# One PSUM bank for the gate and the up product while attention runs

## The chip, the core and the metric

The kernel runs on one core of a Trainium2 chip. The metric is the time of one execution on the device in microseconds (us); lower is better. A difference of 0.2% is about 4.4 us.

## What is computed

The reference normalises x (2 x 1024 tokens of 1024), runs causal attention with 32 query heads and 8 key/value heads on it, and beside it a gated feed-forward layer whose weights are stored as 4-bit numbers (2752 hidden columns), and joins the two. Cut to what matters here:

```python
xn = layernorm(x)
s = attention(xn, wq, wk, wv, wo)            # softmax(q k^T / sqrt(32)), causal, 64 heads in all (2 x 32)
w_gu = scale[g] * (nibble(qw_gu) - (zero[g] + 1))
gate, up = (xn @ w_gu)[..., :2752], (xn @ w_gu)[..., 2752:]
h = silu(gate) * up
f = h @ w_d                                  # w_d rebuilt from 4 bits in the same way
out = x + s * silu(f)
```

## The kernel before

Three stages run one after the other on TensorE: projections (to about 280 us), attention with the gate and up products woven in (`attend_and_expand`, about 280 to 1623 us, its attention part up to about 1385 us), and the down products with the end (`finish`). The change touches the middle one.

That stage is a loop of 88 steps plus two for draining. Each step has eight slots, `i` = 0 to 7, and each of the five engines runs its own queue through the same steps and slots. The queues are written out by hand: what stands where in a slot's code is the order on that engine, and semaphores join the engines.

In step `e` there are these pieces of work:
- One head of attention, in the first 64 steps. In slot `i` TensorE computes the scores of key block ORDER[i] (`scores`, line 1124, one or two matmuls into the two banks `sc_ps`), ScalarE takes their exponentials (`exps`, line 1232), and TensorE multiplies the head before with its values (`outputs`, the `o_ps` rows). A score matmul waits until the exponential two chunks earlier has freed its bank. `pe_maxima` (line 1080, all slots but 3 and 7) finds the maxima for a later head; VectorE reduces them.
- One unit of the feed-forward layer, in all 88 steps: 128 hidden columns for 512 tokens. `gate_up` (line 1183) issues 6 matmuls of 512 columns in each slot: slots 0 to 3 make the gate product, slots 4 to 7 the up product, 24 matmuls each. Four units, t = 0 to 3, share one tile of weights.
- What follows the unit: ScalarE reads the gate product and writes its SiLU to `h` (`gated` of ScalarE, line 1263, which increments `silu_done`); VectorE multiplies that by the up product (`gated` of VectorE, line 1454, which increments `h_done`); ScalarE and GpSimd split `h` into a high and a low half (`rounded`, `hidden`).
- The rebuilding of later weights from 4 bits (`pe_rebuild`, `sz_ps` rows; `dve_rebuild`; `act_high`, in the step code as `highs`; `pool_low`): one half in slots 1 and 5 of every step, and in steps with t = 2 or 3 one more in slots 3 and 7. Each rebuilding matmul waits until VectorE has finished the half before (`wf_done`).

SiLU and the exponential use different tables of ScalarE, so the compiled program has an `ACT_TABLE_LOAD` ahead of each SiLU and another ahead of the next exponential. The plain copies need none.

PSUM has eight banks. `gate_ps` and `up_ps` are one each, and the waits are these:

```python
if i == 0 and ...: pe.wait_ge(silu_done, e)          # gate bank read by ScalarE, one step ago
if i == ST // 2 and ...: pe.wait_ge(h_done, e)       # up bank read by VectorE, one step ago
```

SiLU stands in slot 4 of ScalarE's queue behind the exponentials of slot 4; VectorE's product stands at the head of slot 0 of the next step.

Of the kernel before, what the change touches and what calls it, by code (L numbers as in the profile page):

```python
# [22 lines left out]
ST = S // P  # L23
# [39 lines left out]
def at(m, u, off, unroll=2):  # L63

    k = u + off
    return m + k // unroll, k % unroll
# [715 lines left out]
def attend_and_expand(nc, ctx, small, last_high, drained, q_d, k_d, v_d, o_d, identb, maskb, qT, kT, qk_loaded, vn, v_loaded, probs, p_lo, o, o_stored,  # L782
# [5 lines left out]
    NH = B * HEADS  # L788
    R = 2 * REP
# [18 lines left out]
    with ExitStack() as mem:  # L808
# [6 lines left out]
        def bank(name, shape, dt):  # L815
            return mem.enter_context(nc.psum_tensor(name, shape, dt))
# [9 lines left out]
        o_ps = bank("o_ps", [P, BANK], F32)  # L826
        gu_ps = bank("gu_ps", [P, 2, BANK], F32)
        gate_ps, up_ps = gu_ps[:, 0, :], gu_ps[:, 1, :]
        sz_ps = bank("sz_ps", [P, 2, HALF], F32)

        ones_set = sem("ones_set_a")
# [26 lines left out]
        h_done = sem("h_done")  # L858
# [250 lines left out]
        def tensor(pe):  # L1109
            def scores(m, r, i):  # L1110
                if not exists(m, r):
                    return
                hd, u, q = head(m, r), r // REP, r % REP
                if i == 0 and r == 0 and isinstance(m, int) and m == 0:
                    pe.wait_ge(ones_set, 1)
                if i == 0 and r % 2 == 0:
                    pe.wait_ge(shift_loaded[r // 2 % 2], 64 * ((R // 4) * m + r // 4 + 1))
                for n, (t, c, e) in enumerate(SC):
                    if t != ORDER[i]:
                        continue  # L1120
                    if not isinstance(m, int) or NC * hd + n >= SC_BANKS:
                        pe.wait_ge(exp_done, NC * hd + n + 1 - SC_BANKS)
                    bank = sc_ps[n % SC_BANKS]
                    last = pe.matmul(bank[:, 0:e - c], kT[0:STACK + 1, u, t * P:(t + 1) * P],  # L1124
                                     qT[0:STACK + 1, u, q, c:e], start=True, stop=True)
                    last.then_inc(sc_ready, 1)

            def outputs(m, r, i):

                if not exists(m, r):  # L1130
                    return
                hd, u, k = head(m, r), r // REP, ORDER[i]
                if i == 0:
                    if r % REP == 0:
                        pe.wait_ge(v_loaded[u], 16 * (m + 1))
                    if not isinstance(m, int) or hd >= 1:
                        pe.wait_ge(o_copied, hd)
                n = [k in tiles for tiles in LOW].index(True)
                pe.wait_ge(lo_done, len(LOW) * hd + n + 1)
                for t in range(k, ST):  # L1140
                    q = slice(START[k] + t * P, START[k] + (t + 1) * P)
                    hi, lo = p_hi[:, r % 2, q], p_lo[:, r % 2, q]
                    c = (t - 1) % ST * VW
                    first, final = (i == 0 and t == k), (i == ST - 1 and t == ST - 1)
                    if t > 0:
                        pe.matmul(o_ps[:, c:c + VW], hi, vn[:, u, k, :], start=first, stop=False)  # L1146
                    else:
                        pe.matmul(o_ps[:, c:c + VH], hi, vn[:, u, k, 0:VH], start=first, stop=False)
                        pe.matmul(o_ps[:, c:c + HD], hi, vn[:, u, k, VH:VW], start=False, stop=False)
                    last = pe.matmul(o_ps[:, c:c + VH], lo, vn[:, u, k, 0:VH], start=False, stop=final)  # L1150
                last.then_inc(p_used, 1)

            def gate_up(m, r, i):

                if not unit(m, r):
                    return
                j, u, t = unit(m, r)
                w, e = tile_width(j), count(m, r)
                tokens = slice(t * BANK, (t + 1) * BANK)
                if i == 0 and t == 0:  # L1160
                    pe.wait_ge(lo_half, half_number(j - 1, "g", KT - 2) + 1)
                if i == 3 and t == 0:
                    pe.wait_ge(lo_half, half_number(j - 1, "g", KT - 1) + 1)
                if w < P:
                    to, done = ([gate_ps, up_ps][t % 2], gate_ready) if i < ST // 2 else (None, None)
                    if i == 0 and t == 0:
                        pe.wait_ge(silu_done, e)
                    if i == 0 and t >= 1:
                        pe.wait_ge(h_done, e - 1)
                elif i < ST // 2:  # L1170
                    to, done = gate_ps, gate_ready
                    if i == 0 and (not isinstance(e, int) or e >= 1):
                        pe.wait_ge(silu_done, e)
                else:
                    to, done = up_ps, up_ready
                    if i == ST // 2 and (not isinstance(e, int) or e >= 1):
                        pe.wait_ge(h_done, e)
                if to is None:
                    return
                cols = slice(0, P) if i < ST // 2 else slice(P, 2 * P)  # L1180
                for s in range(2 * (i % (ST // 2)), 2 * (i % (ST // 2)) + 2):
                    for k, (wp, xp) in enumerate([(0, 0), (0, 1), (1, 0)]):
                        last = pe.matmul(to[:, :], wg[:, u, wp, s, cols], xT[:, xp, s, tokens],  # L1183
                                         start=(s == 0 and k == 0), stop=(s == KT - 1 and k == 2))
                if i % (ST // 2) == ST // 2 - 1:
                    last.then_inc(done, 1)

            def step(m, r):
                for i in range(ST):
                    scores(m, r, i)  # L1190
                    for slot, kind, n, j, u, number, _ in halves(m, r):
                        if slot == i:
                            pe_rebuild(pe, kind, n, j, u, number)
                    if maxima_at(m, r, i):
                        pe_maxima(pe, *maxima_at(m, r, i))
                    if i == 1:
                        outputs(*at(m, r, -1, R), 0)
                    if i >= 1:
                        outputs(*at(m, r, -1, R), i)
                    gate_up(m, r, i)  # L1200

            steps(step)

# [18 lines left out]
        def scalar(act, tail):  # L1222
# [100 lines left out]
            def step(m, r):  # L1323
                for i in range(ST):
                    exps(m, r, i)
                    if i == 0:
                        copy_sums(*at(m, r, -2, R))
                    if i == 1:
                        highs(*at(m, r, -1, R), 7)
                    if i == 2:  # L1330
                        rounded(*at(m, r, -1, R))
                    if i in (3, 5, 7):
                        highs(m, r, i - 2)
                    if i == 4:
                        gated(m, r)
                    tables(m, r, i)
                    if count(m, r) == 0 and i == 0:
                        last_high(act)
                    if i in (3, 7):
                        tail(act, R * m + r, i // 4 + 1)  # L1340
                wo_high(m, r)
                tail(act, R * m + r, 0)
# [77 lines left out]
        def vector(dve, tail):  # L1420
# [22 lines left out]
            def gated(m, r):  # L1443
                if not unit(m, r):
                    return
                j, _, t = unit(m, r)
                wt, e, q = tile_width(j), count(m, r), r % 2
                if wt == P:
                    dve.wait_ge(up_ready, e + 1)
                    up = up_ps[:, :]  # L1450
                else:
                    up = (up_ps if t % 2 else gate_ps)[wt:2 * wt, :]
                dve.wait_ge(silu_done, e + 1)
                dve.scalar_tensor_tensor(h[0:wt, q, :], up, H_SCALE / W_SCALE, h[0:wt, q, :], ALU.mult, ALU.mult  # L1454
                                         ).then_inc(h_done, 1)
# [9 lines left out]

            def step(m, r):
                for i in range(ST):
                    if i == 0:
                        gated(*at(m, r, -1, R))
                    if maxima_at(m, r, i):  # L1470
                        dve_maxima(dve, *maxima_at(m, r, i))
                    for slot, kind, n, j, u, number, p in halves(m, r):
                        if slot == i:
                            dve_rebuild(dve, kind, n, j, u, number, p)
                    select(m, r, i)
                    if i in (2, 6):
                        tail(dve, R * m + r, i // 4 + 1)
# [984 lines left out]
```

## Time and profile before

| | |
|---|---|
| median of 3 runs | 2204.02 us (2204.00 to 2204.17) |
| the profiled execution | 2204.33 us, span 2202.6 us |
| mean granted clock of TensorE | 0.999 of full speed |
| TensorE (matmuls) busy | 2179.7 us, 99% of the span |
| VectorE busy | 1523.5 us, 69% |
| GpSimd busy | 1334.6 us, 61% |
| ScalarE busy | 1014.1 us, 46% |

Times of rows are microseconds from the start of the span, PE is TensorE, DVE is VectorE, ACT is ScalarE, POOL is GpSimd. A row that ends in brackets gives the idle time of its engine before it, and who ended that. Matmuls overlap in TensorE's pipeline, so the time that one takes up is read from the start of one group to the start of the next.

### The profile page before, as it was taken

What the parts mean: (1) busy time and instruction counts of PE and PEld (TensorE: products, weight loads), DVE (VectorE), ACT (ScalarE), POOL (GpSimd) and SP (SyncE); (2) the same over time, 40 slices, a digit from 0 to 9 for tenths busy, and PEclk for the clock granted to TensorE, in tenths of its full rate; (3) what the DMA queues carried; (4) which work ended last, traced back from release to release, by engine and by line L of the source; (5) the groups of instructions that cost most, each with busy time, mean ns of one, the idle gap of its engine ahead of it and who ended that gap; (6) DMA issues with size and microseconds to landing.
All of it is one profiled execution on the core that took longest, in us unless ns stands there. A gap on an engine that the chain in (4) does not pass through costs nothing.

```text
span 2202.6 us, 39253 instructions
## 1 busy us (share of the span) xinstructions
PE 2179.7 (99%) x14856; PEld 1106.4 (50%) x14856; DVE 1523.5 (69%) x2272; ACT 1014.1 (46%) x1918; POOL 1334.6 (61%) x1398
## 2 busy tenths in 40 slices
PE   7999999999999999999999999999999999999998
PEld 4555545555555555555555555444444444444443
DVE  5677767777777777777777773377858865555564
ACT  4333156666666666666666667344322221111211
POOL 4855588788878887888878888367620013332332
PEclk9999999999999999999999999999999999999999
DMA  6344212433243332333333333455359874333332
GB/s 206 99 109 101 48 33 59 74 64 59 63 76 76 68 51 71 71 73 69 59 66 66 74 52 61 72 164 172 101 163 327 277 262 149 110 110 110 110 116 89
DMA packets 296128, 230.01 MB, mean 104 GB/s; under 512 B 191664, under 2 KB 260782, under 8 KB 292868
## 3 DMA queue, kind: packets, MB, share of 16 engines
q1 hardware_dynamic: 295940, 227.51, 39.9%
q8 instruction: 117, 1.92, 0.4%
q14 instruction: 71, 0.58, 0.1%
HBM read 136.54 MB, written 90.78 MB: 103 GB/s over the span
## 4 chain that ended last, share of the span: by engine, by line
PE 97%; DVE 1%; ACT 1%; issue 1%; POOL 0%; DMA 0%; DVEq 0%; ACTq 0%; POOLq 0%
PE gu_ps L1183 39%; PE out_ps L1897 9%; PE qk_ps L726 9%; PE out_ps L1877 8%; PE mx_ps L1080 6%; PE sc_ps L1124 6%; PE dn_ps L1886 5%; PE dn_ps L1897 4%; PE o_ps L1146 4%; PE v_ps L709 2%; PE o_ps L1150 2%; PE sz_ps L1093 2%; PE sz_ps L1098 1%; PE tr_ps L695 1%; PE dn_ps L1889 1%
## 5 line engine op out<-in xcount | busy, mean ns | idle before, releaser
L1183 PE MATMUL gu_ps<-xT,wg 128*128 128x512 f16 x4128 | 983.7, 378 | 0.4 <-DVE h L1454 0.4
L1518 POOL TENSOR_TENSOR room<-room 128x1152 f16<-128x1152 f32 x256 | 539.2, 2106 | 40.7 <-ACT room L1232 27.8
L1183 PEld LDWEIGHTS gu_ps<-xT,wg 128*128 128x128 f16 x4128 | 367.7, 97 | 377.6 <-DVE h L1454 0.9
L1232 ACT ACTIVATE room<-sc_ps 128x512 f32<-128x512 f32 (+3 forms) x768 | 349.0, 489 | 369.1 <-PE sc_ps L1124 365.4
L2244 POOL TENSOR_TENSOR xT<-arena,xT 128x1024 f16<-128x1024 f32 x40 | 85.1, 2129 | 411.1 <-ACT xT L2012 411.1
L1513 POOL TENSOR_SCALAR_AFFINE_SELECT room<-room 128x128 f32<-128x128 f32 x512 | 143.8, 296 | 140.8 <-ACT room L1232 140.8
L1361 DVE TENSOR_REDUCE part<-mx_ps 128x2 f16<-128x1024 f32 x128 | 157.0, 1227 | 100.3 <-PE mx_ps L1080 100.2
L1361 DVE TENSOR_REDUCE shift<-mx_ps 128x2 f16<-128x1024 f32 (+3 forms) x256 | 212.8, 831 | 8.8
L726 PE MATMUL qk_ps<-xT,w 128*128 128x512 f16 x960 | 212.8, 379 | 0.0
L1124 PE MATMUL sc_ps<-arena 97*128 97x512 f16 (+3 forms) x768 | 209.7, 327 | 2.3 <-ACT room L1232 2.1
L1146 PE MATMUL o_ps<-arena,room 128*128 128x65 f16 x2240 | 191.1, 191 | 0.0
L1080 PE MATMUL mx_ps<-arena 96*128 96x512 f16 (+3 forms) x768 | 188.0, 325 | 0.6 <-DVE shift L1361 0.6
L1150 PE MATMUL o_ps<-arena,room 128*128 128x33 f16 x2304 | 184.0, 178 | 0.0
L1146 PEld LDWEIGHTS o_ps<-arena,room 128*128 128x128 bf16 x2240 | 160.7, 97 | 32.4
L1150 PEld LDWEIGHTS o_ps<-arena,room 128*128 128x128 f16 x2304 | 148.6, 96 | 37.6
L1877 PE MATMUL out_ps<-room,arena 128*128 128x512 f16 x768 | 165.9, 379 | 0.0
L1356 DVE TENSOR_TENSOR mx_ps<-mx_ps,maskb 128x256 f32<-128x256 f32 x256 | 109.8, 429 | 79.7 <-PE mx_ps L1080 75.2
L726 PEld LDWEIGHTS qk_ps<-xT,w 128*128 128x128 f16 x960 | 93.4, 98 | 107.9 <-issue 0.3
L2012 ACT ACTIVATE xT<-arena 128x1024 f16<-128x1024 f32 x40 | 42.3, 1057 | 224.9 <-DVE arena L2145 221.1
L1492 POOL TENSOR_TENSOR wg<-wf,wg 128x256 f16<-128x256 f32 (+1 forms) x176 | 125.7, 714 | 24.4 <-ACT wg L1208 24.3
L1532 POOL TENSOR_TENSOR hT<-h,hT 128x512 f16<-128x512 f32 (+1 forms) x88 | 104.4, 1186 | 57.1 <-ACT hT L1273 57.1
L1124 PEld LDWEIGHTS sc_ps<-arena 97*128 97x128 f16 x768 | 75.3, 98 | 104.9 <-ACT room L1232 22.0
(181 smaller groups left out, 3203.1 us busy)
## 6 DMA issues: line engine op xcount, KB each, us to landing
hidden_scratch<-hT SPq DMA_DIRECT2D x84, 256.0 KB, 3.0
o_scratch<-room SPq DMA_DIRECT2D x64, 260.0 KB, 9.7
room<-o_scratch SPq DMA_DIRECT2D x16, 1040.0 KB, 7.7
hT_in<-hidden_scratch SPq DMA_DIRECT2D x11, 1344.0 KB, 7.5
arena<-q_scratch SPq DMA_DIRECT2D x48, 256.0 KB, 3.8
stock<-in_qw_d SPq DMA_DIRECT2D x42, 256.0 KB
down_scratch<-wd SPq DMA_DIRECT2D x84, 128.0 KB, 2.8
xin<-in_x SPq DMA_DIRECT2D x16, 512.0 KB, 4.6
```

The costliest lines, as they stand in the source:

```text
L726: last = pe.matmul(qk_ps[bank_of(e)][:, :], w[:, wp, s, j * P:(j + 1) * P], xT[:, xp, s, tc * BANK:(tc + 1) * BANK], start=(s == 0 and k = ...
L1080: last = pe.matmul(mx_ps[:, e, 0:end - first], qT[0:STACK, u, q + e, t * P:(t + 1) * P], kT[0:STACK, u, first:end], start=True, stop=True)
L1124: last = pe.matmul(bank[:, 0:e - c], kT[0:STACK + 1, u, t * P:(t + 1) * P], qT[0:STACK + 1, u, q, c:e], start=True, stop=True)
L1146: pe.matmul(o_ps[:, c:c + VW], hi, vn[:, u, k, :], start=first, stop=False)
L1150: last = pe.matmul(o_ps[:, c:c + VH], lo, vn[:, u, k, 0:VH], start=False, stop=final)
L1183: last = pe.matmul(to[:, :], wg[:, u, wp, s, cols], xT[:, xp, s, tokens], start=(s == 0 and k == 0), stop=(s == KT - 1 and k == 2))
L1232: act.activation(probs[:, r % 2, START[t] + c:START[t] + e], sc_ps[n % SC_BANKS][:, 0:e - c], ACT.Exp, scale=float(1.0 / np.sqrt(HD))).the ...
L1361: dve.tensor_reduce(to, banks[:, :, 0:width], AX_X, ALU.max, negate=True).then_inc(mx_taken, 1)
L1513: pool.affine_select(out=block, in_=block, pattern=[[1, P]], compare_op=ALU.is_ge, fill=0.0, base=0, channel_multiplier=-1).then_inc(causa ...
L1518: pool.tensor_tensor(p_lo[:, r % 2, c], probs[:, r % 2, c], p_hi[:, r % 2, c], ALU.subtract).then_inc(lo_done, 1)
L1877: last = pe.matmul(out_ps[u][:, cols], aT[:, u, xp, s, :], w[:, wp, s, cols], start=(s == 0 and k == 0), stop=(s == KT - 1 and k == 2))
L1897: last = pe.matmul(to, stationary(hp, i), blocks[kind][:, wp, i, :], start=(first and i == 0 and k == 0), stop=(final and i == PAIRS - 1 a ...
```

## The change

While attention runs (units before number 64 = NH), the up product goes into the gate product's bank; afterwards each has its own bank as before. Two waits follow from that: slot 4's matmuls wait for the SiLU of the same unit (`silu_done` at `e + 1`), and slot 0's wait for VectorE's product of the unit before (`h_done` at `e`). Three pieces of work change their place, in all 88 steps: TensorE's `gate_up` of slots 3 and 7 goes ahead of the scores, rebuilding and outputs of its slot; ScalarE's `gated` goes from slot 4 to slot 3, behind that slot's exponentials; VectorE's `gated` goes from slot 0 of the next step to slot 7, ahead of the rest. The bank `up_ps` is given no other use.

```diff
+        SHARED = NH
+
+        def up_bank(e):
+
+            return gate_ps if e < SHARED else up_ps
...
                 elif i < ST // 2:
                     to, done = gate_ps, gate_ready
-                    if i == 0 and (not isinstance(e, int) or e >= 1):
+                    if i == 0 and e >= 1:
                         pe.wait_ge(silu_done, e)
+                    if i == 0 and 1 <= e <= SHARED:
+                        pe.wait_ge(h_done, e)
                 else:
-                    to, done = up_ps, up_ready
-                    if i == ST // 2 and (not isinstance(e, int) or e >= 1):
+                    to, done = up_bank(e), up_ready
+                    if i == ST // 2 and e < SHARED:
+                        pe.wait_ge(silu_done, e + 1)
+                    if i == ST // 2 and e > SHARED:
                         pe.wait_ge(h_done, e)
...
                 for i in range(ST):
+                    if i in (3, 7):
+                        gate_up(m, r, i)
                     scores(m, r, i)
...
-                    gate_up(m, r, i)
+                    if i not in (3, 7):
+                        gate_up(m, r, i)
...
                     exps(m, r, i)
+                    if i == 3:
+                        gated(m, r)
...
-                    if i == 4:
-                        gated(m, r)
...
-                    up = up_ps[:, :]
+                    up = up_bank(e)
...
-                    if i == 0:
-                        gated(*at(m, r, -1, R))
+                    if i == 7:
+                        gated(m, r)
```

On TensorE, from slot 2 to slot 5 of a step with t = 0, before (`gu_ps` is the unit's product, `sc_ps` the scores, `mx_ps` the maxima, `o_ps` the outputs):

```order
L1183 MATMUL gu_ps<-xT,wg 128x512 x6
L1124 MATMUL sc_ps<-arena 128x384
L1124 MATMUL sc_ps<-arena 128x512
L1146 MATMUL o_ps<-arena,room 128x65
...
L1183 MATMUL gu_ps<-xT,wg 128x512 x6
L1124 MATMUL sc_ps<-arena 128x384
L1080 MATMUL mx_ps<-arena 128x384 x2
...
L1183 MATMUL gu_ps<-xT,wg 128x512 x6
L1124 MATMUL sc_ps<-arena 128x256
L1124 MATMUL sc_ps<-arena 128x512
```

The same place of the changed kernel:

```order
L1192 MATMUL gu_ps<-xT,wg 128x512 x12
L1129 MATMUL sc_ps<-arena 128x384
L1129 MATMUL sc_ps<-arena 128x512
L1151 MATMUL o_ps<-arena,room 128x65
...
L1129 MATMUL sc_ps<-arena 128x384
L1085 MATMUL mx_ps<-arena 128x384 x2
...
L1192 MATMUL gu_ps<-xT,wg 128x512 x6
L1129 MATMUL sc_ps<-arena 128x256
L1129 MATMUL sc_ps<-arena 128x512
```

The last six matmuls of the gate product now stand ahead of the scores of slot 3 (384 and 512 columns), and between them and the first six of the up product only scores, maxima and outputs are left.

On ScalarE, from slot 3 to slot 5 of a step with t = 1, before (`room<-sc_ps` are the exponentials, `h<-gu_ps` the SiLU, `wg` and `stock` copies for the rebuilding):

```order
L1232 ACTIVATE room<-sc_ps 128x384
L1232 ACTIVATE room<-sc_ps 128x512
L1208 ACTIVATE wg<-wf 128x256
L1279 ACTIVATE stock<-stock 72x256
L1280 ACTIVATE stock<-stock 72x256
L1232 ACTIVATE room<-sc_ps 128x384
L1263 ACT_TABLE_LOAD
L1263 ACTIVATE h<-gu_ps 128x512
L1232 ACT_TABLE_LOAD
L1232 ACTIVATE room<-sc_ps 128x256
L1232 ACTIVATE room<-sc_ps 128x512 x2
```

The same place of the changed kernel:

```order
L1244 ACTIVATE room<-sc_ps 128x384
L1244 ACTIVATE room<-sc_ps 128x512
L1275 ACT_TABLE_LOAD
L1275 ACTIVATE h<-gu_ps 128x512
L1220 ACTIVATE wg<-wf 128x256
L1291 ACTIVATE stock<-stock 72x256
L1292 ACTIVATE stock<-stock 72x256
L1244 ACT_TABLE_LOAD
L1244 ACTIVATE room<-sc_ps 128x384
L1244 ACTIVATE room<-sc_ps 128x256
L1244 ACTIVATE room<-sc_ps 128x512 x2
```

The load and the SiLU moved up behind slot 3's exponentials, ahead of the copies; the second load still stands ahead of the next exponential, which is now slot 4's.

On VectorE, the end of a step with t = 2 after attention, before (`wf` ends a rebuilding, `h<-gu_ps` is the product with the up half, the `arena` and `room` rows with 512 or 1024 columns belong to the later stage):

```order
L2093 TENSOR_TENSOR arena<-arena 128x512
L1394 TENSOR_SCALAR stock<-stock,lanes 128x256
L1399 TENSOR_TENSOR stock<-stock,sz_ps 128x256
L1403 SCALAR_TENSOR_TENSOR wf<-stock,sz_ps 128x256
L1463 SCALAR_TENSOR_TENSOR room<-room 128x1024
L1454 SCALAR_TENSOR_TENSOR h<-gu_ps,h 128x512
```

The same place of the changed kernel:

```order
L2105 TENSOR_TENSOR arena<-arena 128x512
L1466 SCALAR_TENSOR_TENSOR h<-gu_ps,h 128x512
L1406 TENSOR_SCALAR stock<-stock,lanes 128x256
L1411 TENSOR_TENSOR stock<-stock,sz_ps 128x256
L1415 SCALAR_TENSOR_TENSOR wf<-stock,sz_ps 128x256
L1475 SCALAR_TENSOR_TENSOR room<-room 128x1024
```

The product with the up half now stands ahead of slot 7's rebuilding, where it stood behind it.

## Rows read from the trace of the kernel before

**Rows 1.** The page's first line: the span.

```profile
span 2202.6 us, 39253 instructions
```

**Rows 2.** Busy us by stage: width, PE, PEld, DVE, ACT, POOL; granted clock, DMA.

```profile
280.00:1385.00 1105.00, 1102.34 (x9490) 588.55 (x9489) 822.52 (x1309) 716.79 (x1463) 901.51 (x1070) 1.00 0.34 64
1385.00:1623.00 238.00, 237.43 (x1124) 108.72 (x1122) 154.47 (x260) 82.22 (x168) 138.05 (x132) 1.00 0.50 135
```

**Rows 3.** Waits of TensorE, 280 to 1385 us: total us, times, longest us.

```profile
PE sc_ps L1124 <- ACT room L1232: 2.1, 4, 0.6
```

**Rows 4.** Timeline of TensorE, slots 3 and 4 of one attention step (start us, us).

```profile
806.69 0.55 PE L1124 MATMUL sc_ps<-arena 97*128 97x384 f16 x2
...
807.68 1.46 PE L1183 MATMUL gu_ps<-xT,wg 128*128 128x512 f16 x6
808.98 0.33 PE L1124 MATMUL sc_ps<-arena 97*128 97x384 f16 x1
...
809.64 1.46 PE L1183 MATMUL gu_ps<-xT,wg 128*128 128x512 f16 x6
810.93 0.49 PE L1124 MATMUL sc_ps<-arena 97*128 97x256 f16 x2
```

**Rows 5.** Timeline of ScalarE, the same slots.

```profile
807.12 0.98 ACT L1232 ACTIVATE room<-sc_ps 128x384 f32<-128x384 f32 x2 [0.75 <-PE sc_ps L1124]
...
809.40 0.49 ACT L1232 ACTIVATE room<-sc_ps 128x384 f32<-128x384 f32 x1 [1.00 <-PE sc_ps L1124]
809.91 1.28 ACT L1263 ACT_TABLE_LOAD   x1
811.20 0.60 ACT L1263 ACTIVATE h<-gu_ps 128x512 f32<-128x512 f32 x1
811.82 1.28 ACT L1232 ACT_TABLE_LOAD   x1
```

**Rows 6.** Timeline of ScalarE, copies behind slot 3's exps in two other steps.

```profile
313.90 0.42 ACT L1208 ACTIVATE wg<-wf 128x256 f16<-128x256 f32 x1
314.20 0.41 ACT L1279 ACTIVATE stock<-stock 72x256 f32<-72x256 f32 x1
314.51 0.41 ACT L1280 ACTIVATE stock<-stock 72x256 bf16<-72x256 f32 x1
...
825.62 0.53 ACT L1297 ACTIVATE stock<-stock 8x128 bf16<-8x128 uint8 x2
```

**Rows 7.** Timeline of TensorE, then VectorE, from slot 7 into slot 0.

```profile
815.52 0.44 PE L1124 MATMUL sc_ps<-arena 97*128 97x128 f16 x2
...
816.29 1.46 PE L1183 MATMUL gu_ps<-xT,wg 128*128 128x512 f16 x6
817.59 0.22 PE L1124 MATMUL sc_ps<-arena 97*128 97x128 f16 x1
...
818.08 1.46 PE L1183 MATMUL gu_ps<-xT,wg 128*128 128x512 f16 x6
...
817.79 0.69 DVE L1454 SCALAR_TENSOR_TENSOR h<-gu_ps,h 128x512 f32<-128x512 f32 x1 [0.34 <-PE gu_ps L1183]
```

**Rows 8.** Timeline of TensorE, then VectorE, after attention.

```profile
1464.12 0.44 PE L1093 MATMUL sz_ps<-stock,sel_gu 72*128 72x512 bf16 x1 [0.16 <-DVE wf L1403]
...
1462.39 0.76 DVE L1394 TENSOR_SCALAR stock<-stock,lanes 128x256 uint32<-128x256 uint32 x1
...
1463.64 0.42 DVE L1403 SCALAR_TENSOR_TENSOR wf<-stock,sz_ps 128x256 f32<-128x256 f32 x1
...
1469.40 0.68 DVE L1454 SCALAR_TENSOR_TENSOR h<-gu_ps,h 128x512 f32<-128x512 f32 x1
```

**Rows 9.** The chain's longest pieces, and the span's last window.

```profile
16.68 7.47 PE v_ps L709 x48
27.45 5.24 PE v_ps L709 x48
...
2196.00:2203.00 7.00, 0.58 (x3) 0.09 (x1) 3.27 (x5) 0.63 (x1) 0.00 (x0) 0.70 0.20 75
```

## The prediction

> **What bounds the kernel now.** I read the span first [rows 1], then the busy time by stage, then what TensorE waits for, then the timelines of the slots that the change touches. The stage windows are to show which engine sets the pace: from 280 to 1385 us, where attention runs, TensorE is busy 1102.3 of 1105 us, GpSimd 901.5, VectorE 822.5 and ScalarE 716.8; from 1385 to 1623 us TensorE has 237.4 of 238 [rows 2]. Both stretches are bound by TensorE's own work. The list of its waits in the first is to show that nothing is left to absorb a new one: its largest entry is 2.1 us in 4 waits, score matmuls behind an exponential [rows 3]. So the change can win about 2 us at most there, since it removes no TensorE work, and every wait it adds for TensorE goes into the time in full.
>
> **What the change adds.** Four places have to be costed: slot 4 now waits for the unit's own SiLU, slot 0 for VectorE's product, ScalarE's table loads stand elsewhere, and the order after attention is another.
>
> *Slot 4 and the SiLU.* Let T be the moment at which the gate product's last matmul group ends and the scores of slot 3 start. TensorE's path from T to slot 4's up product is scores, rebuilding and outputs of slot 3, then scores, maxima and outputs of slot 4. In a step with t = 2 the first part takes 806.69 to 807.68 = 0.99 us and the second 808.98 to 809.64 = 0.66 us, without the gate matmuls that stood between them [rows 4]: TensorE is ready at T + 1.65. Six matmuls of 512 columns take 1.29 us [rows 4], 0.215 each, so a step without slot 3's rebuilding is 0.22 shorter, and a step with odd t, whose maxima there are two of 512 columns in place of 384, 0.11 longer: T + 1.43, 1.54, 1.65 and 1.76 for t = 0 to 3.
>
> ScalarE's path from T: the first exponential of slot 3 starts 0.43 after its scores (806.69 to 807.12), the two take 0.98, the load follows 0.02 behind an exponential (809.40 + 0.49 to 809.91) and takes 1.28, the SiLU follows 0.01 later and takes 0.60 [rows 4, 5]. The SiLU ends at T + 3.32. For the way to TensorE I take 0.06, what a TensorE matmul needed behind VectorE (1463.64 + 0.42 to 1464.12) [rows 8]. So the up product can start at T + 3.38, and TensorE waits 1.95, 1.84, 1.73 and 1.62 us, 7.14 over four steps. Before, the same load and SiLU lay beside the gate and up products in different banks, with a whole step to go.
>
> *The load back.* Behind the SiLU stand a copy, the second load and then slot 4's exponential, which frees the bank for the second score matmul of slot 5. From the SiLU's end: copy 0.31 (start to start, 313.90 to 314.20) [rows 6], 0.02, load 1.28, 0.01, exponential 0.49, 0.06 to TensorE [rows 5, 8] = 2.17. TensorE gets there after 0.06 + 1.29 for the up matmuls + 0.11 for slot 5's first scores of 256 columns = 1.46 [rows 4]. A second wait of 0.71. With t = 1 two more copies stand ahead of the load (314.32 to 314.92, 0.60 more), with t = 3 two short ones of 0.53 together, some 0.42 more [rows 6]: waits of 0.71, 1.31, 0.71 and 1.13, together 3.86. In the kernel before, slot 4's exponential stood ahead of both loads, which covered this.
>
> Both waits together are 7.14 + 3.86 = 11.0 us in four steps, and 16 times that in the 64 steps with attention: 176 us. After the second wait the next scores need only exponentials that are then done, and VectorE and GpSimd have more time per step, not less.
>
> *Slot 0 and VectorE.* Let U be the end of slot 7's up product. VectorE starts its product 0.20 after such an end (817.59 to 817.79) and takes 0.69; with 0.06 the bank is free at U + 0.95. TensorE has 815.52 to 816.29 = 0.77 of scores, rebuilding and outputs and 817.59 to 818.08 = 0.49 of scores and maxima ahead of it [rows 7]: U + 1.26, or about U + 0.94 where the rebuilding is absent and the maxima have 384 columns. I cost it at nothing. The cover is this TensorE work, and if VectorE came late by more than 0.3 us, each further 0.1 us would cost 6.4 us over 64 steps.
>
> *After attention.* Units have two banks again, but the new places remain. With t = 2 or 3, slot 7's rebuilding is issued behind the up product, and the next one, in slot 1, stands only one group of six behind it: ready at U + 0.22 + 1.29 = U + 1.51, where two groups lay between before. VectorE has first the product (from U + 0.20, 0.68 long), then the rebuilding's three operations, 1462.39 to 1464.06 = 1.67 [rows 8], then 0.06: U + 2.61. TensorE waits 1.10 us. Of such steps that are followed by a rebuilding in slot 1 there are nine among units 64 to 87: 10 us. During attention slot 1's rebuilding stands behind outputs, scores and maxima too, and is covered. Slot 3's rebuilding of 0.5 + 0.9 us just fits ahead of slot 5's; I leave it at nothing.
>
> **The sum.** 176 + 10 - 2 (the old score waits) = 184 us on the profiled execution of 2204.3 us, whose span is 2202.6: 2388 us. The median of the runs, 2204.02, is 0.3 us lower, which changes nothing. The least known term is the two waits per step. The way from ScalarE to TensorE may be 0.20, as from TensorE to VectorE [rows 7], in place of 0.06, and copies and exponentials may overlap the loads by some 0.3 us; 0.3 us either way on 128 waits is 38 us, so 2350 to 2426 with everything else as worked out.
>
> **The rivals.**
>
> *TensorE's clock falls in the new gaps.* The granted clock reads 1.00 (2.4 GHz) throughout both stretches [rows 2], with no gap there of the size of the new ones. In the last window TensorE is busy for 0.58 us, then idle, and the mean clock is 0.70 [rows 9], so some 4 of those 7 us were at 1.2 GHz: it fell about 2 us after the work ended. A step would have gaps of 1.7 and 0.9 us with 1.3 us of matmuls between. Against it: some 16 us of unbroken matmuls surround them. What coming back costs is read at the start, where 48 matmuls took 7.47 us and the same 48 later 5.24 [rows 9]: 2.23 us, and if that came in each of 64 steps, 143 us, 2531; in a third of them 2436. The Trainium skill's "TensorE: Matmul & The Clock Gate", section "HAM oscillation — how this bites in real kernels", says that waits repeated in each turn of a loop can throttle the clock again in each turn; no stretch of this trace has such a loop.
>
> *VectorE is late at slot 7.* If it were one rebuilding (1.67 us) [rows 8] behind at U in the 32 steps with t = 2 or 3, slot 0 would wait 1.67 - 0.31 more in each: 44 us, 2432. Against it, its product now stands ahead of slot 7's rebuilding, and it is idle a quarter of the stage [rows 2].
>
> *The second wait is not there*, if slot 4's exponential comes 0.7 us sooner than worked out: 16 x 3.86 = 62 us less, 2326. Nothing in the rows gives those 0.7 us.
>
> *A switch of tables costs more than the load.* A drain of ScalarE with each load would lengthen both waits. The rows speak against it: 0.02 us ahead of the load and 0.01 behind it [rows 5]. The Trainium skill's "ScalarE: Activation LUTs", section "What ACT_TABLE_LOAD costs", counts a drain of about 1.38 us with each load of about 1.28; by it the estimate is two times 1.38 in 64 steps more, 2565. The trace agrees on the load alone.
>
> *Not slower: TensorE is not what sets the pace*, and its new gaps are taken out of others, 2204. This decides only where other waits shrink by as much as the new ones add; the stretch holds 1105 - 1102.3 = 2.7 us of idle time [rows 2], against 176 of new waits. It would need the profile's busy time of TensorE to hide waits, and the six-matmul groups follow each other at 0.215 us per matmul, as in slots where nothing could be waited for.
>
> **How the numbers follow.** My forecast, 2388 us, gets 66 in 100; the clock 17, VectorE late 5, no second wait 7, the drain 2, not slower 3. A range of 2340 to 2470 takes in the bounds of the waits, VectorE late and the clock falling in up to about half of the steps; it leaves out the last three rivals and the upper part of the clock's, some 18 in 100. A change of 0.2%, 4.4 us, is about what a measurement of this kernel can tell from none; faster than that gets 0.01, within it 0.02, slower 0.97.
>
> **What would show it.** In the profile after, TensorE's largest wait should be the up product behind ScalarE's SiLU, 64 times, some 114 us in all; the next the scores behind the exponential, some 60 us and 64 times, longest with t = 1; then some 10 us of rebuilding matmuls behind `wf` after 1560 us. Waits behind `h_done` should be near nothing. The stretch of attention should grow by some 174 us and TensorE's busy time should stay at 2180 us with a granted clock near 1.00. If TensorE's busy time grows by more than about 20 us, the clock has fallen; if the wait for the SiLU is under 1.3 us per step, ScalarE's path was taken too long.

## The result and the profile after

| | before | after |
|---|---|---|
| median of the runs, us | 2204.01 | 2414.62 (2413.5 to 2416.6, 4 runs) |
| ratio, 95% interval | | 1.0957 [1.0938, 1.0976] |
| span of the profiled execution, us | 2202.6 | 2414.9 |
| TensorE busy, us | 2179.7 | 2239.1 |
| mean granted clock of TensorE | 0.999 | 0.988 |

The changed kernel is 210 us slower, 9.6%. The prediction was 2388 us, with a range of 2340 to 2470. One execution of `rebuild_first` (8119 us) and one of `rebuild_first_filled` (9814 us) lie far from all others of their kernels and are left out below. First lines of the page of after, then the shares of the chain that ended last:

```profile
span 2414.9 us, 39301 instructions
...
PE 2239.1 (93%) x14856; PEld 1121.0 (46%) x14856; DVE 1467.7 (61%) x2272; ACT 1010.7 (42%) x1918; POOL 1337.5 (55%) x1398
...
PE 79%; ACT 11%; DVE 6%; issue 3%; POOL 0%; DMA 0%; ACTq 0%; DVEq 0%; POOLq 0%
```

TensorE was busy for 99% of the span and is now for 93%; ScalarE has come into the chain with 11%. What TensorE waits for, by the list of waits of after (engine, line, waited for: us in total, times, longest):

```profile
PE gu_ps L1192 <- ACT h L1275: 98.2, 64, 1.9
PE sc_ps L1129 <- ACT room L1244: 39.7, 51, 1.1
PE mx_ps L1085 <- DVE shift L1373: 8.9, 32, 0.4
...
PE sz_ps L1098 <- DVE wf L1415: 5.6, 13, 0.9
...
PE sz_ps L1103 <- DVE wf L1415: 2.1, 2, 1.0
```

[rows 3] had one such entry, of 2.1 us. The first line is the up product behind the SiLU, once in each of the 64 steps; the second the scores of slot 5 behind slot 4's exponential. The two engines in one such step, TensorE first (the output matmuls are left out):

```profile
901.79 0.54 PE L1129 MATMUL sc_ps<-arena 97*128 97x384 f16 x2
902.17 0.38 PE L1103 MATMUL sz_ps<-szd,stock 85*128 85x512 bf16 x1
...
902.95 0.49 PE L1085 MATMUL mx_ps<-arena 96*128 96x384 f16 x2
...
905.16 1.47 PE L1192 MATMUL gu_ps<-xT,wg 128*128 128x512 f16 x6 [1.56 <-ACT h L1275]
906.47 0.27 PE L1129 MATMUL sc_ps<-arena 97*128 97x256 f16 x1
907.27 0.39 PE L1129 MATMUL sc_ps<-arena 97*128 97x512 f16 x1 [0.53 <-ACT room L1244]
```

```profile
902.22 0.98 ACT L1244 ACTIVATE room<-sc_ps 128x384 f32<-128x384 f32 x2 [2.05 <-PE sc_ps L1129]
903.21 1.28 ACT L1275 ACT_TABLE_LOAD   x1
904.51 0.60 ACT L1275 ACTIVATE h<-gu_ps 128x512 f32<-128x512 f32 x1
905.00 0.41 ACT L1220 ACTIVATE wg<-wf 128x256 f16<-128x256 f32 x1
905.43 1.28 ACT L1244 ACT_TABLE_LOAD   x1
906.72 0.77 ACT L1244 ACTIVATE room<-sc_ps 128x384 f32<-128x384 f32 x2
```

From the scores at 901.79 the up product starts 3.37 us later (3.38 was worked out for it) and the scores behind the load back 5.48 us later (5.49). The first number is 3.31 to 3.37 in all 64 steps. ScalarE works through without a gap; TensorE stands beside it. A listed wait counts from the modelled end of the last matmul, which lies up to 0.18 us (an output matmul's listed length) behind the point where the next could have followed. I add 0.165 per wait where I compare with the prediction, and call it the hidden part; in this step 905.16 - 901.79 - 1.65 = 1.72, where the list has 1.56.

TensorE's busy time grew by 59 us, though its matmuls are the same 14856. Part is that hidden part; the rest is the clock. Windows of 1 us in another step (width, then busy of TensorE, its weight loads, VectorE, ScalarE, GpSimd, then the granted clock, DMA share, GB/s):

```profile
458.00:459.00 1.00, 0.89 (x12) 0.52 (x9) 0.19 (x1) 0.98 (x3) 0.60 (x2) 1.00 0.56 133
459.00:460.00 1.00, 0.00 (x0) 0.00 (x0) 0.96 (x2) 0.99 (x2) 1.00 (x1) 1.00 0.95 246
460.00:461.00 1.00, 0.50 (x3) 0.21 (x3) 0.24 (x1) 0.98 (x3) 0.96 (x2) 0.94 0.55 154
461.00:462.00 1.00, 1.00 (x4) 0.45 (x3) 0.00 (x0) 1.00 (x1) 0.50 (x1) 0.50 0.04 8
...
464.00:465.00 1.00, 1.00 (x15) 0.58 (x14) 0.33 (x1) 0.19 (x1) 0.67 (x1) 0.85 0.60 221
465.00:466.00 1.00, 1.00 (x6) 0.48 (x5) 1.00 (x2) 0.00 (x0) 1.00 (x1) 1.00 0.14 41
```

TensorE waits from 458.9 to 460.5, and just behind that its clock falls from 2.4 to 1.2 GHz (0.50) and comes back at about 464.3. Going through all windows of 1 us from 285 to 1645 and adding up twice what the granted clock lacks of 1.00, I find 16 such falls and 58.0 us at 1.2 GHz; the kernel before has none there.

### The profile page after: what moved, and what is told of

Same layout as the page of the kernel before. It is cut to its first block, busy times and chain, and to the rows that moved or that the text cites. A ratio compares the mean times of both kernels' runs of the same rounds, so it can differ in the third digit from the quotient of the medians.

```text
span 2414.9 us, 39301 instructions
## 1 busy us (share of the span) xinstructions
PE 2239.1 (93%) x14856; PEld 1121.0 (46%) x14856; DVE 1467.7 (61%) x2272; ACT 1010.7 (42%) x1918; POOL 1337.5 (55%) x1398
## 4 chain that ended last, share of the span: by engine, by line
PE 79%; ACT 11%; DVE 6%; issue 3%; POOL 0%; DMA 0%; ACTq 0%; DVEq 0%; POOLq 0%
PE gu_ps L1192 32%; PE out_ps L1909 9%; PE qk_ps L726 8%; PE out_ps L1889 7%; PE dn_ps L1898 4%; PE mx_ps L1085 4%; PE sc_ps L1129 4%; PE dn_ps L1909 3%; ACT L1275 3%; ACT room L1244 3%; PE o_ps L1151 2%; ACT L1244 2%; PE v_ps L709 2%; DVE shift L1373 1%; PE sz_ps L1098 1%
## 5 line engine op out<-in xcount | busy, mean ns | idle before, releaser
L1192 PE MATMUL gu_ps<-xT,wg 128*128 128x512 f16 x4128 | 982.7, 384 | 98.5 <-ACT h L1275 98.2
L1192 PEld LDWEIGHTS gu_ps<-xT,wg 128*128 128x128 f16 x4128 | 380.9, 98 | 518.9 <-ACT h L1275 105.3
L1129 PE MATMUL sc_ps<-arena 97*128 97x512 f16 (+3 forms) x768 | 224.4, 336 | 41.5 <-ACT room L1244 39.7
L1466 DVE SCALAR_TENSOR_TENSOR h<-gu_ps,h 128x512 f32<-128x512 f32 (+1 forms) x88 | 60.8, 691 | 151.0 <-PE gu_ps L1192 144.4
L1504 POOL TENSOR_TENSOR wg<-wf,wg 128x256 f16<-128x256 f32 (+1 forms) x176 | 118.5, 673 | 51.0 <-ACT wg L1220 48.7
```

## The experiments

The theories, formed from this profile: **A**, the time is set by ScalarE's order: two exponentials, load, SiLU, copies, load, exponential, one behind the other from slot 3's scores on, so that it matters little which TensorE instruction meets the delay. **B**, it is set by the shared bank, whose up product waits for the SiLU. **C**, the falls of the clock come from the gap at slot 4 and cost some 17 us.

**Own banks, all new places** (`own_banks`):

```diff
-            return gate_ps if e < SHARED else up_ps
+            return up_ps
...
-                    if i == 0 and 1 <= e <= SHARED:
-                        pe.wait_ge(h_done, e)
...
-                    if i == ST // 2 and e < SHARED:
-                        pe.wait_ge(silu_done, e + 1)
-                    if i == ST // 2 and e > SHARED:
+                    if i == ST // 2 and e >= 1:
                         pe.wait_ge(h_done, e)
```

> All new places of the work, but gate and up products in their own banks with the old waits. Theory A (ScalarE's order): the load, the SiLU, the copies and the second load now stand ahead of slot 4's exponential, so TensorE only meets the same delay later, at slot 5's scores: about 2.66, 3.15, 2.44 and 2.75 us for t = 0 to 3 in place of two waits, 176 us in 64 steps, 2390 to 2430 us in all, and no wait for the SiLU in slot 4. Theory B (the shared bank): the waits of the up product for the SiLU, some 109 us, go away and nothing takes their place: about 2306 us or less.

Measured: 2485.5 us, ratio 1.1271 [1.1253, 1.129]. Without the shared bank the kernel is 71 us slower still. Its largest wait, and one instance of it:

```profile
PE sc_ps L1129 <- ACT room L1240: 159.6, 66, 3.2
```

```profile
919.77 0.27 PE L1129 MATMUL sc_ps<-arena 97*128 97x256 f16 x1
922.81 0.61 PE L1129 MATMUL sc_ps<-arena 97*128 97x512 f16 x1 [2.77 <-ACT room L1240]
```

There is no wait for the SiLU, and the scores of slot 5 wait the whole chain out: 159.6 us and 66 times the hidden part, 170.5, where 176 was worked out. Theory B falls. Theory A has the wait right and the time wrong by 55 us, because of the clock: one long gap in place of two shorter ones goes with 42 falls and 195 us at 1.2 GHz (windows to 1700 us, as this kernel's attention ends later).

**Own banks, SiLU back in slot 4** (`own_banks_silu4`), the edit on ScalarE on top of the one above:

```diff
                     exps(m, r, i)
-                    if i == 3:
-                        gated(m, r)
...
                         highs(m, r, i - 2)
+                    if i == 4:
+                        gated(m, r)
```

> Own banks, TensorE and VectorE in their new places, ScalarE's SiLU back in slot 4 behind that slot's exponential. Theory A: both large waits are gone; what is left are the rebuilding matmuls after attention (5 to 10 us) and the maxima of slot 1 behind VectorE (9 to 14 us): 2215 to 2230 us, granted clock 1.00. Theory B, for which ScalarE's place does not matter: the same time as the kernel with own banks and the SiLU in slot 3.

Measured: 2260.3 us, 1.0255 [1.024, 1.0271], no fall of the clock. Moving this one piece of work on ScalarE is worth 225 us, against B. It is 30 us above A's range. Of what is left:

```profile
PE sc_ps L1129 <- ACT room L1240: 16.9, 36, 1.4
PE mx_ps L1085 <- DVE shift L1369: 8.8, 32, 0.4
...
PE sz_ps L1103 <- DVE wf L1411: 2.1, 2, 1.0
```

The first line is what A missed. 15.0 of its 16.9 us lie in the 32 steps with t = 1 or 3, at the scores of slot 6, which wait for exponentials behind the load back; in these steps ScalarE has more copies ahead of its loads. With TensorE's gate product ahead of slot 3's scores the whole row of ScalarE's work starts later against TensorE's; that this is why they wait is argued, not tested.

**Shared bank, SiLU back in slot 4** (`shared_silu4`), the same edit on ScalarE in the changed kernel:

> The changed kernel with the SiLU back in slot 4 on ScalarE. Theory A: the up product waits for two exponentials of slot 3, one of slot 4, load and SiLU, 2.1 to 2.4 us per step (about 146 us), and the second wait at slot 5's scores is gone: 2374 to 2407 us with the small waits of 20 us and the clock. Theory B: the wait for the SiLU grows by the one exponential, 0.5 us in 64 steps or 32 us, less the second wait of 48: about 2398 us. Both forbid a time near 2204: sharing costs its wait with either place of the SiLU.

Measured: 2464.5 us, 1.1183 [1.1159, 1.1207], beyond both. The wait for the SiLU:

```profile
PE gu_ps L1192 <- ACT h L1275: 157.6, 64, 3.2
```

With the hidden part 168 us, not 146: I had left out that the copies, too, now stand ahead of the SiLU. The rest is the clock, 35 falls and 154 us at 1.2 GHz. The four kernels with TensorE's and VectorE's new places, with their falls of the clock:

| | SiLU in slot 3 | SiLU in slot 4 |
|---|---|---|
| own banks | 2485.5 us, 42 | 2260.3 us, 0 |
| shared bank | 2414.6 us, 16 (the change) | 2464.5 us, 35 |

So neither the bank nor ScalarE's place has a price of its own. With the SiLU in slot 4 sharing costs 204 us; with it in slot 3 it gives back 71, because the second wait is there anyway and the first one only cuts the gap in two.

**The gap filled** (`filled_gap`):

```diff
                     if i == ST // 2 and e < SHARED:
+                        for _ in range(7):
+                            pe.matmul(up_ps[:, :], wg[:, u, 0, 0, 0:P], xT[:, 0, 0, tokens], start=True, stop=True)
                         pe.wait_ge(silu_done, e + 1)
```

> The changed kernel with seven more matmuls of 512 columns per attention step on TensorE ahead of slot 4's wait for the SiLU, written into the up bank that is unused then and read by nobody; they take 1.5 us, less than the wait. Theory C (clock): the gap at slot 4 is what lets the clock fall to 1.2 GHz in some 17 of the 64 steps, at a net cost of about 1.0 us each, so the granted clock reads 1.00 and the time falls by about 17 us to 2398. Rival: the falls cost nothing, since the ScalarE chain sets the step, or they come from the second gap: 2415 us or more.

Measured: 2401.85 us, 1.0898 [1.0882, 1.0914], granted clock 1.00, no fall. More matmuls make the kernel 12.8 us faster: C holds, at 0.8 us net per fall. The waits that are left with the clock whole:

```profile
PE sc_ps L1129 <- ACT room L1246: 50.8, 66, 1.1
...
PE gu_ps L1194 <- ACT h L1277: 1.3, 4, 0.4
```

The second wait is now 50.8 + 66 x 0.165 = 61.7 us, where the prediction had 62: in after it was smaller because a slowed TensorE comes later to it.

**Slot 7's rebuilding first** (`rebuild_first`): TensorE issues slot 7's rebuilding ahead of its up product, and VectorE has its product behind it.

```diff
                 for i in range(ST):
+                    if i == 7:
+                        for slot, kind, n, j, u, number, _ in halves(m, r):
+                            if slot == i:
+                                pe_rebuild(pe, kind, n, j, u, number)
...
-                        if slot == i:
+                        if slot == i and i != 7:
                             pe_rebuild(pe, kind, n, j, u, number)
...
-                    if i == 7:
-                        gated(m, r)
                     if maxima_at(m, r, i):
                         dve_maxima(dve, *maxima_at(m, r, i))
...
                             dve_rebuild(dve, kind, n, j, u, number, p)
+                    if i == 7:
+                        gated(m, r)
```

> The changed kernel with slot 7's rebuilding put back ahead of the up product on TensorE, and VectorE's product put behind slot 7's rebuilding. Theory A: the 32 waits of slot 1's maxima behind VectorE (8.9 us, 14 with the part that the list hides) and the waits of rebuilding matmuls after attention (7.7 us, 10 with that part) come from VectorE doing its product ahead of slot 7's rebuilding; both go: about 2391 us, give or take 5 for the clock. Rival: these waits are set by other VectorE work, and the time stays at 2415.

Measured: 2398.3, 2422.4 and 2422.8 us, 1.0955 [1.0898, 1.1012], above both theories in two of three executions. The waits of the maxima and most of those after attention went, as A says; the time did not:

```profile
PE sz_ps L1103 <- DVE wf L1419: 2.1, 2, 1.0
PE sz_ps L1098 <- DVE wf L1419: 1.0, 3, 0.5
PE mx_ps L1085 <- DVE shift L1377: 0.6, 2, 0.4
```

The profiled execution (2422.4 us, clock 0.968) has 44 falls of the clock. An execution of the same program at 0.989 took 2398.3. So 24 us lie between two executions of this kernel, and they differ in their clock. The first of the three lines stays: two rebuildings near the end of the stage, which wait 1.0 us each. `late_gate`, next, has no such line.

**Gate product late** (`late_gate`): TensorE's slot 3 in the old order, all else as in the change.

```diff
-                    if i in (3, 7):
+                    if i == 7:
                         gate_up(m, r, i)
...
-                    if i not in (3, 7):
+                    if i != 7:
                         gate_up(m, r, i)
```

> The changed kernel with TensorE's gate product of slot 3 back behind that slot's scores, rebuilding and outputs. Theory A (ScalarE's chain runs from slot 3's scores): the exponentials of slot 3 and the first load are then over or under way when the gate product ends, so the up product waits 0.3 to 0.5 us in place of 1.6 to 1.95, and the load back still costs its 0.7 to 1.3 us: about 87 us in 64 steps in place of 176, no fall of the clock, about 2313 us. Rival (the new order leaves time for reading, as the change is described): with 0.66 us between gate and up product in place of 1.65 the wait grows by 1 us per step, 2475 us or more.

Measured: 2317.5 us, 1.0515 [1.0498, 1.0533], no fall of the clock; 2313 was expected.

```profile
PE sc_ps L1129 <- ACT room L1244: 50.5, 65, 1.1
PE gu_ps L1192 <- ACT h L1275: 22.2, 64, 1.0
```

```profile
857.82 1.46 PE L1192 MATMUL gu_ps<-xT,wg 128*128 128x512 f16 x6
857.25 0.98 ACT L1244 ACTIVATE room<-sc_ps 128x384 f32<-128x384 f32 x2 [0.75 <-PE sc_ps L1129]
858.24 1.28 ACT L1275 ACT_TABLE_LOAD   x1
```

With less TensorE work between gate and up product the wait for the SiLU falls from 98.2 to 22.2 us. In this step (t = 2) the exponentials of slot 3 are over and most of the load is made when the gate product ends at 859.28; the load, which began here while that product was still being made, ends 0.24 us later.

**Sharing alone** (`shared_old_places`): both waits of the shared bank, `gate_up` behind the rest of its slot everywhere, SiLU in slot 4, VectorE's product in slot 0.

```diff
-                    if i in (3, 7):
-                        gate_up(m, r, i)
...
-                    if i not in (3, 7):
-                        gate_up(m, r, i)
+                    gate_up(m, r, i)
...
-                    if i == 3:
-                        gated(m, r)
...
+                    if i == 4:
+                        gated(m, r)
...
-                    if i == 7:
-                        gated(m, r)
+                    if i == 0:
+                        gated(*at(m, r, -1, R))
```

> One bank for both products, the two waits that this needs, and every piece of work in its old place. Theory A: slot 4's up product waits for slot 4's exponential, load and SiLU, some 2.1 to 2.2 us, and slot 0 for VectorE's product, some 0.5: 171 us in 64 steps, and with a gap of 2.2 us the clock falls in a part of the steps: 2375 to 2415 us, so the new places of the work bought little or nothing. Rival: they were what kept the loss down, and without them it is far larger, over 2450 us.

Measured: 2424.8 us, 1.1004 [1.0988, 1.102], 10 us above A's range, 24 falls of the clock. Its two waits:

```profile
PE gu_ps L1192 <- ACT h L1272: 130.2, 64, 2.4
PE gu_ps L1192 <- DVE h L1463: 40.2, 65, 1.7
```

The new places together are thus worth 10 us of some 220. They did remove the wait for VectorE at slot 0 (40.2 us) and paid with others.

**Gate product copied** (`copied_gate`): VectorE frees the bank with a copy to `h`, and ScalarE takes the SiLU of that in slot 4. TensorE has slot 3's gate product behind scores and rebuilding, and slot 7 as in `rebuild_first`. The lines for TensorE's order and for ScalarE are left out here:

```diff
-                        pe.wait_ge(silu_done, e + 1)
+                        pe.wait_ge(gate_copied, e + 1)
...
+                dve.wait_ge(gate_ready, e + 1)
+                if e >= 2:
+                    dve.wait_ge(hlo_done, e - 1)
+                dve.tensor_copy(h[:, q, :], gate_ps[:, :]).then_inc(gate_copied, 1)
...
+                    if i == 3:
+                        copy_gate(m, r)
                     if maxima_at(m, r, i):
```

> One bank for both products, but in slot 3 VectorE copies the gate product from PSUM to h, which frees the bank, and ScalarE takes the SiLU of that copy in its old place, slot 4. TensorE: gate product of slot 3 behind scores and rebuilding and ahead of the outputs; in slot 7 rebuilding, up product, then the rest; VectorE's product behind slot 7's rebuilding. Theory A: the load is off the path, the copy takes about 0.2 + 0.7 us and is covered by 1.05 us of TensorE's work: no wait in slot 4, 0 to 0.1 us at slot 0 and its scores: 2204 to 2216 us with granted clock 1.00. Rival (any reader of the shared bank between gate and up product costs a wait): 0.5 us or more per step, 2240 us or more.

Measured: 2310.5 us, 1.0484 [1.0468, 1.0499], with a granted clock of 0.996 and 5 falls. That is far above A's range; it lies in the rival's, but not for the rival's reason. No wait is left in slot 4, and two others are large:

```profile
PE mx_ps L1086 <- DVE shift L1383: 52.4, 62, 1.2
PE sz_ps L1099 <- DVE wf L1425: 22.9, 32, 1.3
```

```profile
802.27 0.69 DVE L1486 COPY h<-gu_ps 128x512 f32<-128x512 f32 x1 [1.55 <-PE gu_ps L1193]
802.88 2.15 DVE L1416 TENSOR_SCALAR stock<-stock,lanes 128x256 uint32<-128x256 uint32 x1
802.78 2.11 POOL L1551 TENSOR_TENSOR room<-room 128x1152 f16<-128x1152 f32 x1
```

VectorE stands idle for 1.55 us in front of the copy, and slot 3's rebuilding and the maxima wait behind it. The rebuilding's shift and mask then takes 2.15 us, against 0.34 at best: it starts while a GpSimd operation runs and ends 0.14 us behind it. The same holds elsewhere: in the changed kernel 22 of these operations take over 0.6 us, and each ends 0.15 us behind the GpSimd operation that ran when it began.

**The last two**: `rebuild_first_filled` is `rebuild_first` with the seven matmuls of `filled_gap`; `copied_gate_late` has the copy behind slot 3's rebuilding:

```diff
-                    if i == 3:
-                        copy_gate(m, r)
                     if maxima_at(m, r, i):
...
                             dve_rebuild(dve, kind, n, j, u, number, p)
+                    if i == 3:
+                        copy_gate(m, r)
```

> The kernel with slot 7's rebuilding first, plus the seven matmuls that fill the gap of slot 4 (their result is read by nobody). Theory C (clock): in the kernel with the rebuilding first, the waits behind VectorE did go, and what they gave back was lost to more falls of TensorE's clock (44 in place of 16); with the gap filled there are none, and the gain over the filled kernel of 2401.9 us is what the waits were, 20 to 24 us: 2378 to 2382 us. Rival: moving the rebuilding costs something else that the list of waits hides: 2395 us or more.

> The kernel with the copied gate product, its copy put behind slot 3's rebuilding in VectorE's queue in place of ahead of it. Theory A: VectorE stood idle ahead of the copy and the rebuilding and maxima behind it came late (75 us of waits of TensorE behind VectorE, 91 with the part that the list hides); with the rebuilding first these waits go: 2204 to 2225 us. Rival: VectorE has no room for a copy of 0.7 us per step wherever it stands: 2270 us or more.

Measured: 2386.7 us, 1.0828 [1.0806, 1.085], no fall of the clock, for the first: 15 us less than `filled_gap`, a little short of the 20 to 24. With the clock held, the moved rebuilding gives its gain; what swallowed it was the clock. For the second 2237.35 us, 1.0151 [1.0136, 1.0166]: 73 us less than with the copy in front, 12 us above A's range. What is left is mostly one wait, in the 32 steps with t = 0 or 1:

```profile
PE mx_ps L1086 <- DVE shift L1383: 19.7, 32, 0.7
```

```profile
806.14 0.69 DVE L1486 COPY h<-gu_ps 128x512 f32<-128x512 f32 x1 [0.74 <-PE gu_ps L1193]
805.81 2.11 POOL L1551 TENSOR_TENSOR room<-room 128x1152 f16<-128x1152 f32 x1 [0.19 <-ACT room L1251]
806.74 1.25 DVE L1458 TENSOR_SCALAR stock<-stock 85x128 f32<-85x128 f32 x1
807.92 0.42 DVE L1378 TENSOR_TENSOR mx_ps<-mx_ps,maskb 128x256 f32<-128x256 f32 x1
```

An operation for a later tile (1.25 us) stands between the copy and the maxima. In the changed kernel it mostly takes 0.18 us; here it ends 0.07 us behind a GpSimd operation that ran when it began. I did not try to move either. No version was faster than the kernel before.

## Why the prediction was right, and what it missed

That TensorE's stage had no idle time to absorb a wait held: the new waits went into the time. The range held because it had room for VectorE being late and for some falls of the clock, which the 2388 itself did not have. The four terms and the clock against the measurement, with the hidden part of 0.165 us per wait added:

| term | predicted, us | measured, us |
|---|---|---|
| up product behind the SiLU | 114 | 98.2 + 64 x 0.165 = 108.8 |
| slot 4's first scores, t = 0 and 1 | in the line above | some 6, in no list |
| scores of slot 5 behind the load back | 62 | 39.7 + 51 x 0.165 = 48.1 (61.7 with the clock held) |
| slot 0 behind VectorE's product | 0 | 0, no such entry |
| rebuilding after attention | 10 | 7.7 + 15 x 0.165 = 10.2 |
| maxima of slot 1 behind VectorE | not seen | 8.9 + 32 x 0.165 = 14.2 |
| falls of the clock | a rival, 2.23 per fall | 16 falls, 12.8 by the filled gap |

- The chain per step was right to 0.02 us at both ends, 3.38 and 5.49 against 3.37 and 5.48 in the step shown. TensorE's path beside it was taken too short in steps without slot 3's rebuilding: T + 1.43 and 1.54 for t = 0 and 1, where `own_banks`, whose up product waits for nothing, has 1.63 and 1.72 on average. There slot 4's first scores wait some 0.2 us for slot 3's first exponential, which the list of waits does not show. In the changed kernel such a step has the two rows below, 0.22 us apart, where the next matmul otherwise follows an output by 0.03; that exponential ends at 863.10. The whole delay is the same; some 6 us of it stand earlier.

```profile
862.94 0.18 PE L1155 MATMUL o_ps<-arena,room 128*128 128x33 f16 x1
863.16 0.34 PE L1129 MATMUL sc_ps<-arena 97*128 97x384 f16 x1
```

- The load alone counts, with no drain: the rows of after show 1.28 us, 0.01 and 0.02 us from its neighbours, so the rival of a drain with each load was rightly small.
- The rebuilding after attention was right as a sum by luck: the nine waits ahead of slot 1's rebuilding are there, most of 0.44 and a hidden part and not 1.10, some 6 us in all; six that were not foreseen, four in slot 5 and two of 1.0 in slots 3 and 7, make up the other 4.
- The term that was left out is VectorE at slot 7. The prediction said that during attention "slot 1's rebuilding stands behind outputs, scores and maxima too, and is covered", and followed only that one. The late rebuilding also holds up VectorE's maxima of slot 0, for which TensorE's maxima of slot 1 wait, in 32 steps. `rebuild_first` shows the cause: its entry there is 0.6 us. The rival "VectorE is late at slot 7" had looked for this lateness at slot 0, with 44 us; there it cost nothing.
- The clock was given 17 in 100 as a rival; it happens, in 16 of 64 steps, at 0.8 us net each. The price of 2.23 was too high: a fall lasts 3.6 us on average here (58.0 / 16), which takes at most 1.8 us of TensorE's work, and the second wait is then shorter, 39.7 us in all against 50.8 with the gap filled. The Trainium skill's "TensorE: Matmul & The Clock Gate", section "HAM oscillation — how this bites in real kernels", says that waits repeated in each turn of a loop can throttle the clock again in each turn. The trace agrees that it falls again and again, but not in each turn: in 16 of 64 here, and in 42 of 64 with one longer gap (`own_banks`).
- The sign named for the clock, more than some 20 us of growth in TensorE's busy time, does not tell: `late_gate` has 28.6 us more (2208.3 against 2179.7) and no fall, since the hidden part of each wait counts as busy.
- 2388 + 14 + 13 = 2415 is about the measured time. Counted from the trace alone, the waits with their hidden part are 181.3 us, less 3.3 us of listed waits before, the scores of slot 4 some 6, and 58.0 us at half the clock lose up to 29: 213, where the span grew by 212.3.
- What the prediction had not seen is that its two waits are one chain. It costed the first as the price of the shared bank; `own_banks` shows that without it the second would have been as long as both. The sum did not depend on this, its reading did.

What stays open is which of the steps have a fall of the clock. In the profiled execution most falls come in three successive steps, with twelve steps or 242 us from one such group to the next (from 461, 703 and 946 us), and none is in a step with t = 3. No run was made to move them.

## What to carry to other kernels

Before a reader is given a deadline, look at what stands ahead of it in its engine's queue, table loads included: here a 0.60 us SiLU ended 3.3 us after the scores that start its chain, and putting TensorE's gate product behind those scores, later and not earlier, cut the wait from 98 to 22 us. If a bank must be freed soon, free it with an operation that needs nothing loaded, on an engine that is then not waiting for anything else: together with other orders on TensorE and ScalarE that took the cost from 210 to 33 us (the copy's own share was not measured). And waits of one chain are not additive: taking one away can leave the time, or raise it.

## What the hardware showed

Two gaps in TensorE's stream in most steps of some 20 us, one of 1.45 to 1.9 us and one of up to 1.1 us, went with falls of the granted clock to 1.2 GHz in 16 of 64 steps, 3.6 us each on average (58.0 / 16); one gap of 2.25 to 3.2 us in each step with 42 falls (`own_banks`). Shorter gaps do not rule a fall out: `copied_gate`, with no wait over 1.3 us, has 5, each behind gaps of 0.99 and 1.17 us in one step, while `late_gate` and `filled_gap`, with waits of up to 1.1 us, have none. Filling the gap with seven matmuls that nobody reads took all falls away and was 12.8 us faster than idling. Two executions of one program differed by 24 us, at mean clocks of 0.968 and 0.989.

One VectorE operation on SBUF (the shift and mask of the rebuilding, 128x256) took from 0.34 to 2.28 us in these traces. Where it began while a GpSimd operation ran, it never ended before that operation, in any of the twelve traces; mostly it ended 0.15 us behind it. So the 2.15 us of `copied_gate` are the rest of a GpSimd operation of 2.11 us. Moving an operation on VectorE can thus make it longer, by what it then meets on GpSimd.
